# Differential self-attention: one table for the order within a step, and score pairs placed between the column-tiled matmuls

## What was changed

The lists of what each step does are replaced by one table, `ORDER`, with a row for each of a group's four steps, and one generator, `plan`, that TensorE, ScalarE and VectorE all follow. Score matmuls are now handled by pairs (`g` = 0 and 1 together), and there are 3, 3, 2 and 1 items of scores or maxima in the four rows, where there were 5, 4, 4 and 4 single ones. In each row the table says where they stand against the two halves of the exponentials' inputs ("left", "right"), the sums and the products. The sums of the group before are issued between the halves of the second step, not behind both. The mean square of the result is issued ahead of the first half of a step, not behind the second. The buffers and banks are as they were, and so is GpSimd's part. The diff, without the removed constant and without lines that only rename:

```diff
 
         stream = []
         for h in range(NH):
-            stream += [("scores", h, i, n, g) for i in range(2) for n in range(TT) for g in range(2)]
+            stream += [("scores", h, i, n) for i in range(2) for n in range(TT)]
             if h:
-                stream.insert(len(stream) - 4 * TT + 2, ("maxima", h - 1))
+                stream.insert(len(stream) - 2 * TT + 1, ("maxima", h - 1))
         stream.append(("maxima", NH - 1))
-        LEAD, SHARE = 28, (5, 4, 4, 4)
-        uses, taken = {-1: stream[:LEAD]}, LEAD
-        for st in range(STEPS + TAIL):
-            uses[st] = stream[taken:taken + SHARE[st % TT]]
-            taken += SHARE[st % TT]
-        use_at = {key: i for i, key in enumerate(stream)}
-
-
-        products = {st: [] for st in range(STEPS + TAIL)}
-        for h in range(NH):
-            products[TT * h + TT + 1].append(("sums", h))
-            for c in range(TT):
-                products[TT * h + c + 2].append(("pv", h, c))
-        product_at = {key: i for i, key in enumerate(
-            k for st in range(STEPS + TAIL) for k in products[st] if k[0] == "pv")}
-        normalised = {TT * h + TT + 2: h for h in range(NH)}
-        squared = {2 * TT * g + 2 * TT + 3: g for g in range(NH // 2)}
-        rms_of = {2 * TT * g + 3 * TT: g for g in range(NH // 2)}
-        finished = {2 * TT * g + 3 * TT + 1: g for g in range(NH // 2)}
-
-
-        turns = []
-        for st in range(STEPS + TAIL):
-            if st < STEPS:
-                turns += [("exp", st, pair) for pair in range(2)]
-            if st in rms_of:
-                turns.append(("rms", rms_of[st]))
-            turns += [key for key in products[st] if key[0] == "sums"]
+        LEAD = 14
+
+        def singles(item):
+            return [(*item, g) for g in range(2)] if item[0] == "scores" else [item]
+
+        use_at = {key: i for i, key in enumerate(key for item in stream for key in singles(item))}
...
+        ORDER = (("scores", "rms", "left", "scores", "right", "scores", "products"),
+                 ("scores", "finish", "left", "sums", "scores", "scores", "right", "products"),
+                 ("left", "quotient", "scores", "right", "products", "scores"),
+                 ("left", "squares", "right", "products", "scores"))
+        LAG = 2
+
+        def plan():
+            at = LEAD
+            for st in range(STEPS + 2 * TT):
+                h, c = divmod(st, TT)
+                for what in ORDER[c]:
+                    if what == "scores":
+                        if at < len(stream):
+                            yield what, stream[at]
+                        at += 1
+                    elif what in ("left", "right"):
+                        if st < STEPS:
+                            yield "exp", (st, ("left", "right").index(what))
+                    elif what == "products":
+                        if 0 <= st - LAG < STEPS:
+                            yield what, divmod(st - LAG, TT)
+                    elif what in ("sums", "quotient"):
+                        if 0 <= h - 1 < NH:
+                            yield what, h - 1
+                    elif what == "squares":
+                        if h % 2 == 0 and h >= 2:
+                            yield what, h // 2 - 1
+                    elif h % 2 and h >= 3:
+                        yield what, (h - 3) // 2
+
+
+        turns = [(what, *key) if what == "exp" else (what, key) for what, key in plan()
+                 if what in ("exp", "sums", "rms")]
...
 
-                for key in uses[-1]:
-                    run(key)
-                for st in range(STEPS + TAIL):
-                    for pair in range(2):
-                        if st < STEPS:
-                            shifted(st, pair)
-                        for key in uses[st][2 * pair:2 * pair + 2]:
-                            run(key)
-                    if st in rms_of:
-                        g = rms_of[st]
-                        bank = turn_free(("rms", g))[:, 0, :]
-                        pe.wait_ge(sems["squares_done"], g + 1)
+                for item in stream[:LEAD]:
+                    for key in singles(item):
+                        run(key)
+                for what, key in plan():
+                    if what == "scores":
+                        for single in singles(key):
+                            run(single)
+                    elif what == "exp":
+                        shifted(*key)
+                    elif what == "products":
+                        product(*key)
+                    elif what == "sums":
+                        sums(key)
+                    elif what == "rms":
+                        bank = turn_free(("rms", key))[:, 0, :]
+                        pe.wait_ge(sems["squares_done"], key + 1)
                         pe.matmul(bank[:, :], head_mean[:, :], squares[:, :], start=True, stop=True
                                   ).then_inc(sems["turn_ready"], 1)
-                    for key in products[st]:
-                        if key[0] == "sums":
-                            sums(key[1])
-                        else:
-                            product(*key[1:])
-                    for key in uses[st][4:]:
-                        run(key)
...
-                for st in range(STEPS + TAIL):
-                    if st < STEPS:
-                        for pair in range(2):
-                            if st >= PB and pair == 0:
-                                h, c = divmod(st - PB, TT)
-                                act.wait_ge(sems["products_done"], product_at["pv", h, c] + 1)
-                                if c < TT - 1:
-                                    act.wait_ge(sems["added"], 4 * h + (2 if c < 2 else 4))
-                            slot = ready(("exp", st, pair))
-                            act.activation(probs[:, st % PB, 2 * pair:2 * pair + 2, :], slot[:, :, :], ACT.Exp,
-                                           scale=SCALE).then_inc(sems["turn_read"], 1)
-                    if st in rms_of:
-                        g = rms_of[st]
-                        bank = ready(("rms", g))[:, 0, :]
-                        if g:
-                            act.wait_ge(sems["rms_done"], g)
+                for what, key in plan():
+                    if what == "exp":
+                        st, pair = key
+                        if st >= PB and pair == 0:
+                            h, c = divmod(st - PB, TT)
+                            act.wait_ge(sems["products_done"], st - PB + 1)
+                            if c == TT - 1:
+                                act.wait_ge(sems["turn_ready"], turn_at["sums", h] + 1)
+                            else:
+                                act.wait_ge(sems["added"], 4 * h + (2 if c < 2 else 4))
+                        slot = ready(("exp", st, pair))
+                        act.activation(probs[:, st % PB, 2 * pair:2 * pair + 2, :], slot[:, :, :], ACT.Exp,
+                                       scale=SCALE).then_inc(sems["turn_read"], 1)
+                    elif what == "sums":
+                        bank = ready(("sums", key))[:, 0, :]
+                        if key:
+                            act.wait_ge(sems["inverse_done"], key)
+                        act.activation(log_sum[:, :], bank[:, :], ACT.Ln).then_inc(sems["turn_read"], 1)
+                        act.wait_ge(sems["turn_read"], turn_at["sums", key] + 1)
+                        if key:
+                            act.wait_ge(sems["output_read"], key)
+                        act.activation(inv_sum[:, :], log_sum[:, :], ACT.Exp, scale=-1.0
+                                       ).then_inc(sems["inverse_done"], 1)
+                    elif what == "squares":
+                        act.wait_ge(sems["diff_done"], key + 1)
+                        if key:
+                            act.wait_ge(sems["turn_ready"], turn_at["rms", key - 1] + 1)
+                        act.activation(squares[:, :], diff[:, :], ACT.Square).then_inc(sems["squares_done"], 1)
+                    elif what == "rms":
+                        bank = ready(("rms", key))[:, 0, :]
+                        if key:
+                            act.wait_ge(sems["rms_done"], key)
                         act.activation(log_ms[:, :], bank[:, :], ACT.Ln, bias=rms_eps[:, :]
                                        ).then_inc(sems["turn_read"], 1)
-                        act.wait_ge(sems["turn_read"], turn_at["rms", g] + 1)
-                        if g:
-                            act.wait_ge(sems["out_done"], g)
+                        act.wait_ge(sems["turn_read"], turn_at["rms", key] + 1)
+                        if key:
+                            act.wait_ge(sems["out_done"], key)
                         act.activation(rms[:, :], log_ms[:, :], ACT.Exp, scale=-0.5).then_inc(sems["rms_done"], 1)
-                    for key in products[st]:
-                        if key[0] == "sums":
```

(43 more changed lines are left out.)

## The program it belongs to

```python
def _L0_attn_ref(x, Wq, Wk, Wv, Wo, ...):          # E = 512, H = 16, HD = 16, x is (4, 512, 512)
    q = _rope_interleaved((x @ Wq.T).reshape(b, t, 2 * H, HD), cos, sin).reshape(b, t, H, 2, HD)
    k = _rope_interleaved((x @ Wk.T).reshape(b, t, 2 * H, HD), cos, sin).reshape(b, t, H, 2, HD)
    v = (x @ Wv.T).reshape(b, t, H, 2 * HD)
    q1, q2 = (q[:, :, :, 0], q[:, :, :, 1])
    k1, k2 = (k[:, :, :, 0], k[:, :, :, 1])
    p1 = softmax(einsum('bthd,bshd->bhts', q1, k1) * HD ** -0.5)
    o1 = einsum('bhts,bshd->bthd', p1, v)
    p2 = softmax(einsum('bthd,bshd->bhts', q2, k2) * HD ** -0.5)
    o2 = einsum('bhts,bshd->bthd', p2, v)
    attn = o1 - lam * o2
    rms = rsqrt(mean(attn * attn, axis=-1, keepdims=True) + EPS)
    attn = attn * rms * gamma * (1.0 - LAMBDA_INIT)
    return attn.reshape(b, t, H * 2 * HD) @ Wo.T

x = _layernorm(x + _L0_attn_ref(x, ...))            # the stage that the change touches is inside
x = _layernorm(x + _L0_xattn_ref(x, ctx_1024, ...))
x = _layernorm(x + _L0_ffn_ref(x, ...))
```

## The kernel as it stood

| | |
|---|---|
| time, median of 3 runs | 1711.42 us (1706.05 to 1717.9) |
| the profiled execution: its time, its span | 1705.77 us, 1704.1 us |
| granted TensorE clock, mean of the span | 0.906 of full speed |
| busy in the span: TensorE, VectorE, ScalarE, GpSimd | 1392.0, 1063.8, 768.3, 634.8 us |
| self-attention's reductions on VectorE (L746) | 512, 321.7 us busy, idle before them 114.9 us |
| its exponentials on ScalarE (L685) | 256, 248.3 us busy, idle before them 144.8 us |
| its additions on GpSimd (L731) | 128, 313.7 us busy |
| busy from 400 to 500 us: TensorE, VectorE, ScalarE, GpSimd | 86.09, 77.95, 63.84, 66.33 us |

### One profiled run, no edit

The page is one execution under the profiler, slowest core; times in us unless marked ns, Lnnn a source line. Parts: engine busy times, 40 slices in busy tenths (PEclk is TensorE's granted clock), DMA queues, the critical chain, the costliest instruction groups (busy, mean ns, idle before and its releaser), DMA issues. The chain is left out here.

```text
span 1704.1 us, 21228 instructions
## 1 busy us (share of the span) xinstructions
PE 1392.0 (82%) x7023; PEld 799.9 (47%) x7023; DVE 1063.8 (62%) x1890; ACT 768.3 (45%) x1008; POOL 634.8 (37%) x309
## 2 busy tenths in 40 slices
PE   5995788888888888099599279999998556999996
PEld 4884333333333332076486033333332444888885
DVE  5543777877778774357558557777774675243443
ACT  3221265666666667336437124455455315232331
POOL 1333266666666666502204124444445410010011
PEclk9998599999999999599799568999999785999998
DMA  4553511222122120443624673333320636001101
GB/s 163 193 200 140 180 49 53 63 64 64 51 69 64 56 59 20 127 174 142 224 75 182 189 185 83 89 88 89 88 52 27 235 112 249 1 1 50 50 1 50
DMA packets 90636, 172.59 MB, mean 101 GB/s; under 512 B 15780, under 2 KB 18852, under 8 KB 89000
## 3 DMA queue, kind: packets, MB, share of 16 engines
q1 hardware_dynamic: 90536, 171.30, 31.5%
HBM read 106.23 MB, written 63.96 MB: 100 GB/s over the span
## 5 line engine op out<-in xcount | busy, mean ns | idle before, releaser
L746 DVE TENSOR_REDUCE self_neg_max<-self_ps_s 128x1 f32<-128x512 f32 x512 | 321.7, 681 | 114.9 <-PE self_ps_s L596 114.8
L685 ACT ACTIVATE self_probs<-self_ps_t 128x1024 f32<-128x1024 f32 x256 | 248.3, 1021 | 144.8 <-PE self_ps_t L617 142.2
L731 POOL TENSOR_TENSOR self_partial<-self_probs 128x1024 f32<-128x1024 f32 x64 | 156.9, 2470 | 204.8 <-ACT self_probs L685 204.8
L1180 DVE TENSOR_REDUCE cross_neg_max<-cross_ps_s 128x1 f32<-128x496 f32 x256 | 171.0, 668 | 90.6 <-PE cross_ps_s L1034 89.6
L596 PE MATMUL self_ps_s<-self_k_stack,self_q_stack 48*128 48x512 f32 x512 | 181.8, 457 | 53.8 <-DVE self_neg_max L746 26.7
L1141 ACT ACTIVATE cross_probs<-cross_ps_t 128x1024 f32<-128x1024 f32 x128 | 125.3, 1021 | 151.4 <-PE cross_ps_t L1056 151.2
L1034 PE MATMUL cross_ps_s<-cross_k_stack,cross_q_stack 96*128 96x512 f32 x256 | 129.3, 514 | 55.4 <-DMA cross_k_stack<-scratch_ck 29.9
L642 PE MATMUL self_ps_o<-self_probs,self_v 128*32 128x512 f32 x1024 | 139.6, 618 | 24.3 <-DVE self_first L762 12.6
L731 POOL TENSOR_TENSOR self_partial<-self_partial,self_probs 128x1024 f32<-128x1024 f32 x64 | 156.8, 2472 | 1.3
L1164 POOL TENSOR_TENSOR cross_partial<-cross_probs 128x1024 f32<-128x1024 f32 x32 | 75.7, 2384 | 217.5 <-ACT cross_probs L1141 217.5
L596 PEld LDWEIGHTS self_ps_s<-self_k_stack,self_q_stack 48*128 48x128 f32 x512 | 81.3, 198 | 141.6 <-DVE self_neg_max L746 114.3
(11 more groups left out here) (189 smaller groups left out, 2680.0 us busy)
## 6 DMA issues: line engine op xcount, KB each, us to landing
self_q_stack<-scratch_q SPq DMA_DIRECT2D x192, 64.0 KB, 2.2
self_k_stack<-scratch_k SPq DMA_DIRECT2D x192, 64.0 KB, 2.2
cross_q_stack<-scratch_cq SPq DMA_DIRECT2D x48, 256.0 KB, 4.0
cross_k_stack<-scratch_ck SPq DMA_DIRECT2D x48, 256.0 KB, 6.1
scratch_q<-parts SPq DMA_DIRECT2D x8, 1024.0 KB, 4.0
scratch_k<-parts SPq DMA_DIRECT2D x8, 1024.0 KB, 4.0
scratch_ck<-m_parts SPq DMA_DIRECT2D x16, 512.0 KB, 2.7
scratch_cq<-m_parts SPq DMA_DIRECT2D x16, 512.0 KB, 2.7
```

What stands on the lines that cost most here:

```text
L685: act.activation(probs[:, st % PB, 2 * pair:2 * pair + 2, :], slot[:, :, :], ACT.Exp, scale=SCALE).then_inc(sems["turn_read"], 1)
L731: pool.tensor_tensor(total, former if c == 1 else total, probs[:, st % PB, heads, :], ALU.add).then_inc(sems["added"], 1)
L746: dve.tensor_reduce(neg_max[:, h % 2, col:col + 1], bank[:, :], AX_X, ALU.max, negate=True).then_inc(sems["scores_read"], 1)
L1180: dve.tensor_reduce(neg_max[:, h % 2, col:col + 1], bank[:, 0:NK], AX_X, ALU.max, negate=True)
```

## A guess before measuring

The prediction took no engine as full in self-attention, VectorE's reductions waiting 3.2 us a group for TensorE's scores. Cutting this to about 1.8 us would give back about 48 us over 32 groups: 1663 us, range 1643 to 1693.

## Timing with the edit

The edit cost 4.2% of the run time.

The changed kernel takes 1780.07 us (median of 4 runs, 1775.03 to 1788.96) and the kernel before 1708.74 us (median of 4): a ratio of 1.0419, 95% interval 1.0348 to 1.049. It is slower by 4.2%; the forecast was 1663 us.

What follows compares the result with a forecast made beforehand.

Steps and rivals of the forecast that it cites:

- gaps on VectorE: Self-attention: VectorE's reductions idle for TensorE's scores, 3.2 us a group; largest gap 2.27 us shrinks to about 0.9, most close.
- Idle falls from 3.2 to about 1.8 us, a group takes 13.6 to 13.8: Self-attention, each head group: VectorE's idle time before reductions shrinks, from groups of 14.70 and 15.77 us (mean 15.23).
- the mean of both kinds, 11.9: Self-attention: VectorE's work per head group, about 11.9 us of the mean 15.23, from 77.95 busy of 100 us.
- its extra work filling gaps: Every second group: the final scaling fills the gap behind the sums, which shrinks from 2.27 to about 0.9 us.
- 32 groups give back about 48 us: Whole self-attention stage, about 487 us before: total saving from shorter groups; nothing outside the stage changes.
- The named way to the other side: TensorE's in-order queue, three banks: waiting scores hold back exponentials' inputs and sums, 1 us a group, about 1743; slower, 0.05.

## Review

### Why the prediction was wrong

**The main cause is TensorE's clock, for which the prediction had no term.** The prediction looked for gaps on VectorE, and let most of them close because VectorE would find a full bank; that TensorE then waits for a busy VectorE, and what this does to the clock, had no place in the sum. The new order puts three of a group's nine items of scores into its first step, right behind one at the end of the step ahead. In every second group (the others have the matmul of the mean square in between) VectorE then has eight reductions in a row, TensorE gets its three banks back one by one every 0.6 us, and the granted clock falls from 1.00 (2.4 GHz) to 0.50 (1.2 GHz) in that step; a product of eight passes right behind it takes 1.93 us in place of 1.06. It falls again behind the 1.6 us in which TensorE waits for VectorE's difference of the two halves. From 400 to 500 us the clock is 0.79 where it was 0.98. With ten matmuls added in the first step, and nothing else, the clock there is 1.00 and the kernel takes 1709.95 us in place of 1780.07: without the low clock it is 70 us faster, the added work already paid. With one score pair moved to the fourth step, and none added, it takes 1720.94 us. With eight matmuls added in the second step instead, the clock is 0.90 and the kernel takes 1760.59 us: the fall in the first step stays and only the one behind the difference goes, so the place counts more than the amount.

The Trainium skill describes a case like this in "TensorE: Matmul & The Clock Gate", section "A second HAM failure mode: psum-queue depth-cycling": short idle times between groups of matmuls that cycle through banks make the clock swing between its two levels. This trace agrees for the first fall: TensorE is busy 0.60, 0.86 and 0.89 of the microseconds from 410, 411 and 412 us, the clock begins to fall in the last of them, and no stop in them is longer than 0.55 us.

**"Idle falls from 3.2 to about 1.8 us, a group takes 13.6 to 13.8": right in the sum for one kind of group, in part by luck.** In the changed kernel VectorE stands idle before its reductions for 3.7 us a group, not 1.8. With the first step filled and the clock full, the plain group takes 13.78 us, and VectorE stands idle before its reductions for 1.7 us in it (0.48 + 0.73 + 0.46), as forecast. But it also waits about 1.0 us for the transposed maxima, which had no term, and works only 11.06 us, where the forecast took the mean of both kinds, 11.9. The group with the difference was taken to be no longer, its extra work filling gaps. It takes 17.00 us: 3.22 us more, nearly all of it VectorE's extra work (14.23 against 11.06 us), which filled no gap. The pair comes to 30.8 us, no better than the 30.5 us of before, and this is why the kernel with the clock restored only equals the kernel before.

**The difference beside GpSimd: a missing term.** Before, it took 0.86 us a time. After, VectorE reaches it just when GpSimd has started an addition, and it takes 2.52 us, ending 0.54 us behind that addition; the quotient just ahead of it, which reads one operand from PSUM, takes 0.69 us. Moved to where GpSimd is idle, with squares, mean square and final scaling moved behind it, it takes 0.74 us, and the kernel with the filled first step goes from 1709.95 to 1690.2 us. (The kernels before, measured beside the two, agree within 1 us.) These 20 us are the collision's price as far as the other moves are neutral; the 1.78 us by which the difference is shorter are 28 us in 16 groups, so not all of it arrives. The Trainium skill states the rule in "SBUF — State Buffer", section "SBUF: two separate sides": a VectorE operation with two SBUF inputs and a GpSimd operation that reads SBUF hold the shared port pair for their whole length, one after the other. The trace agrees for the difference.

**"32 groups give back about 48 us": too much even so.** With full clock and no collision the groups take 13.96 and 15.54 us, and the kernel 1690.2 us, 19 us under its kernel before (1709.46). The added matmuls are little of it: without them two groups at full clock take 13.96 and 15.31 us. The shorter group holds the difference (0.74 us), the longer one the mean square, 1.12 us on TensorE, and TensorE is busy 1.18 us more in it (14.78 against 13.60). The 1.58 us between them are 25 us in 16 groups, about the distance from 1663 to 1690. That the mean square makes them is argued from these rows; no run left it out.

**The sum.** From 1663: 27 us for the longer kind of group, 20 us for the collision, 70 us for the clock make 1780. They do so by construction, since each is the difference of two measured times or what is left, and the shares depend on the order in which the causes are taken away: with the difference moved and no matmul added the kernel takes 1720.31 us, 60 us less than the changed one, and the filled first step then brings 30 us more. So part of the collision's price is paid through the clock.

**The named way to the other side** said that a score waiting for a bank holds back TensorE's queue, at 1 us a group and 1743 us in all. It was half right: such a wait does hold TensorE. But at full clock the same waits, in the same order, gave a plain group of 13.78 us, under the 14.70 of the shorter kind before. They cost through the clock, and more than the price named, 71 us in place of 32.

What isn't settled is what sets off a fall. In the kernel before, TensorE was busy only 0.49, 0.47 and 0.43 of the microseconds from 403, 404 and 418, and the clock stayed at 1.00; with the first step filled it stood still for 1.57 us behind the difference, and the clock stayed at 1.00 too. So neither the busy share of a microsecond nor a single stop tells. Why the clock stays low for about 3 us behind the difference in some groups and for 13 us in others, and why eight matmuls in the second step take away the fall behind the difference, is open too.

### What to carry to other kernels

Where TensorE is paced by another engine, waits that look free in a schedule can lower its clock, and the matmuls behind them then take nearly twice as long (1.93 us in place of 1.06 here); read the granted clock beside the busy share, and spread the paced matmuls over the steps rather than heap them in one. A quick test is to issue matmuls twice in the sparse stretch: if the kernel gets faster by doing more, the clock is the cost. When an order is moved, look up which of VectorE's operations with two SBUF inputs now meet GpSimd.

### What the runs showed of the hardware

Doubling ten matmuls a group on an engine that was 92% busy made the kernel 70 us faster, at a clock of 1.00 in place of 0.79. A stop of TensorE of about 1.6 us was followed by a clock of 0.50 in one kernel and of 1.00 in the other. And VectorE's difference, queued while GpSimd ran two additions back to back (410.18, 4.68 us for both), took 2.29 us and ended 0.55 us behind them; queued ahead of an addition, VectorE's final scaling took 0.74 us, as against 1.42 us in the kernel before, where it started within one (400.15, with GpSimd's two additions lasting from 398.65 for 5.15 us).
